# Attention with q and k in two scaled fp16 parts, two 64-row array tiles and units of half a head

## The diff under test

The two parts. q and k are scaled by a power of two found at run time from a bound on their size (the largest input magnitude times the column sums of absolute weights, plus the bias), and split into two fp16 parts each. Three products (low by high, high by low, high by high) fill 48 rows, plus a mask row and two rows for the maxima's two fp16 parts: 51 rows, in place of 100. Rows 0 to 50 and 64 to 114 hold two copies of k, and two different blocks of 512 queries, so that two matmuls stand in different 64-row tiles of the array.

The order. The unit is half a head, 1024 queries: 32 jobs in place of 16 heads. The maxima of a job are 32 chunks, taken from the ring alternately as two banks by one reduce and as one bank by another; transposes of the maxima and of the output, and late projections, take a turn of the single bank. The maxima are 16 chunks ahead of the job.

The rest. The stage that split the projections and the DRAM scratch are gone: the parts stay in SBUF, and heads are loaded from there, two buffers instead of three. The first eight heads are projected ahead of the maxima, the other eight in late turns of the ring, with GpSimd doing their split. v's bias is added after the attention, in the transposed output. Loops are unrolled. The exponential is one instruction for 1024 queries and one key tile, in both versions; the weighting by v takes four groups of 256 queries in place of 512.

The core of the diff, added lines only:

```diff
+def plan(NT, JOBS, CHUNKS, late, first_piece, leading):
+    AHEAD = 16
+    groups = []
+    count = {"order": 0, "incs": 0, "chunk": 0, "turn": 0}
+    held = {0: (None, False), 2: (None, False)}
+    def add(kind, job, at, n, bank):
+        late_kind = kind == "late"
+        if not late_kind:
+            count["incs"] += n
+        after, after_act = held[bank]
+        groups.append(Group(kind, job, at, n, bank, None if late_kind else count["order"], count["incs"], after, after_act))
+        if late_kind:
+            held[bank] = (at, True)
+        else:
+            held[bank] = (count["order"], False)
+            count["order"] += 1
+        return len(groups) - 1
+    due, late_due = [], list(late)
+    def step(aux):
+        turn = count["turn"]
+        count["turn"] = 1 - turn
+        if turn and aux:
+            kind, job, at = aux.pop(0)
+            return add(kind, job, at, 1, 2)
+        job, at = divmod(count["chunk"], CHUNKS)
+        n = min(1 if turn else 2, CHUNKS - at)
+        i = add("chunk", job, at, n, 2 if turn else 0)
+        count["chunk"] += n
+        if at + n == CHUNKS:
+            due.append([len(groups) + 4, ("max", job, 0)])
+        return i
+    def ready():
+        found = [d for d in due if d[0] <= len(groups)]
+        for d in found:
+            due.remove(d)
+        return [d[1] for d in found]
+    total = JOBS * CHUNKS
+    lead, pieces, done = [], list(range(first_piece, leading)), 0
+    want = CHUNKS + AHEAD
+    waiting = []
+    while count["chunk"] < want:
+        waiting += ready()
+        lead.append(("group", step(waiting)))
+        if pieces:
+            lead.append(("piece", pieces.pop(0)))
+    while waiting or due:
+        waiting += ready()
+        if not waiting:
+            waiting += [d[1] for d in due]
+            due.clear()
+        count["turn"] = 1
+        lead.append(("group", step(waiting)))
+    lead += [("piece", at) for at in pieces]
+    slots, late_at = {}, []
+    for j in range(JOBS):
+        places = [(kt, x) for kt in range(NT) for x in ((0, 1) if kt % 2 or kt == NT - 1 else (0,))]
+        for i, (kt, x) in enumerate(places):
+            found = []
+            if (kt, x) == (4, 0) and j:
+                waiting.append(("out", j - 1, 0))
+            if (kt, x) == (6, 0) and j and late_due:
+                waiting.append(("late", j, late_due.pop(0)))
+            goal = min(total, CHUNKS * (j + 1) + AHEAD + CHUNKS * (i + 1) // len(places))
+            while count["chunk"] < goal:
+                waiting += ready()
+                found.append(step(waiting))
+            waiting += ready()
+            if count["chunk"] >= total:
+                if kt >= 8:
+                    waiting += [d[1] for d in due]
+                    due.clear()
+                while waiting:
+                    count["turn"] = 1
+                    found.append(step(waiting))
+            slots[j, kt, x] = found
+            late_at += [(j, kt) for i in found if groups[i].kind == "late"]
+    add("out", JOBS - 1, 0, 1, 2)
+    return groups, lead, slots, late_at
...
+def attention(nc, g, name, n, out, kvT, xT, ranges, w, bias, brow, group, part, v_all, keep=None, mask_row=None, also=()):
+    sides = [(kvT, n), (xT, TOK)]
+    tiles = cut(n, P)
+    NT = len(tiles)
+    PAIRS = -(-NT // 2)
+    JOBS = 2 * NH
+    QROWS = TOK // 2
+    CH = 4
+    WIDE = -(-n // CH)
+    chunk0 = [min(c * WIDE, n - WIDE) for c in range(CH)]
+    CHUNKS = CH * QROWS // P
+    MASKROW, LOWROWS, MROWS, ROWS = 32, 33, 49, 51
+    TILE2 = 64
+    blocks = ([(0, 0, c0, cs) for c0, cs in cut(n, BANK)] + [(0, 1, c0, cs) for c0, cs in cut(TOK, BANK)]
+              + [(1, 0, c0, cs) for c0, cs in cut(n, BANK)] + [(1, 1, c0, cs) for c0, cs in cut(TOK, BANK)])
+    HALF = len(blocks) // 2
+    EARLY = HALF - 2
+    pieces = [("block", i) for i in range(HALF)] + [("value", t) for t in range(NT)] + [("block", i) for i in range(HALF, 2 * HALF)]
+    LEADING = HALF + NT
+    FULLS = 8
+    groups, lead, slots, late_at = plan(NT, JOBS, CHUNKS, list(range(LEADING, len(pieces))), EARLY, LEADING)
+    last_chunk = {gr.job: gr.order for gr in groups if gr.kind == "chunk"}
+    order_of = {(gr.kind, gr.job): gr.order for gr in groups if gr.kind in ("max", "out")}
...
+               [("q", [P, 2, QROWS], F16), ("k", [P, 2, NT * P], F16), ("v", [P, 2, NT, 2 * DH], F32),
+                ("p", [P, 2, 2, 2, BANK], F32), ("late", [P, 2, BANK], F32), ("mx", [P, 2, CHUNKS], F32), ("nm", [P, 2, CH], F32),
+                ("mparts", [P, 2, 2, CH], F16), ("mt", [4 * CH, 2, P], F16), ("o_t", [P, BANK // 2], F32), ("rs", [P, 2, CH * 2], F32),
+                ("xmax", [P, 2, KC], F32), ("xabs", [P, 2, KC], F32), ("rows", [1, 2, D], F32), ("v8", [1, 8], F32),
+                ("alpha", [P, 3], F32), ("abias", [P, 2, KC], F32)],
+               [("s", [P, 2, 2, BANK], F32), ("ring", [P, 3, BANK], F32), ("acc", [P, BANK], F32)]) as (s, b, block):
...
+        def load_keys(sp, h):
+            of = slice(h % 8 * DH, (h % 8 + 1) * DH)
+            for o in (0, TILE2):
+                sp.dma_start(b.k[o:o + DH, h % 2, 0:n], part[of, h // 8, 0, 0, 0:n]).then_inc(k_in[h % 2], 16)
+                sp.dma_start(b.k[o + DH:o + 2 * DH, h % 2, 0:n], part[of, h // 8, 0, 0, 0:n]).then_inc(k_in[h % 2], 16)
+                sp.dma_start(b.k[o + LOWROWS:o + MROWS, h % 2, 0:n], part[of, h // 8, 0, 1, 0:n]).then_inc(k_in[h % 2], 16)
+        def load_queries(sp, h, half):
+            of = slice(h % 8 * DH, (h % 8 + 1) * DH)
+            to = slice(half * BANK, (half + 1) * BANK)
+            for o, c0 in ((0, half * QROWS), (TILE2, half * QROWS + BANK)):
+                sp.dma_start(b.q[o:o + DH, h % 2, to], part[of, h // 8, 1, 0, c0:c0 + BANK]).then_inc(q_in[h % 2][half], 16)
+                sp.dma_start(b.q[o + DH:o + 2 * DH, h % 2, to], part[of, h // 8, 1, 1, c0:c0 + BANK]).then_inc(q_in[h % 2][half], 16)
+                sp.dma_start(b.q[o + LOWROWS:o + MROWS, h % 2, to], part[of, h // 8, 1, 0, c0:c0 + BANK]).then_inc(q_in[h % 2][half], 16)
+        def max_rows(sp, j):
+            sp.wait_ge(s.ring_out, order_of["max", j] + 1)
+            if j:
+                sp.wait_ge(s.m_in, 32 * j)
+            h, half = j // 2, j % 2
+            for u, o in enumerate((0, TILE2)):
+                sp.dma_start(b.q[o + MROWS:o + ROWS, h % 2, half * BANK:(half + 1) * BANK].rearrange("i (t c) -> i t c", t=CH),
+                             b.mt[2 * CH * u:2 * CH * (u + 1), j % 2, :]).then_inc(s.m_in, 16)
...
+            for j in range(JOBS):
+                max_rows(sp, j)
+                if j % 2 == 0 and j and j // 2 + 1 < NH:
+                    h = j // 2 + 1
+                    if h == 8:
+                        sp.wait_ge(s.hi, 2 * HALF - EARLY)
+                        sp.wait_ge(s.lo, 2 * HALF - EARLY)
+                    sp.wait_ge(s.scores, 2 * NT * 2 * (h - 1))
+                    load_keys(sp, h)
+                    load_queries(sp, h, 0)
+                    load_queries(sp, h, 1)
...
+            def ring_group(gr):
+                if gr.after is not None:
+                    pe.wait_ge(s.evac if gr.after_act else s.ring_out, gr.after + 1)
+                if gr.kind == "chunk":
+                    h, half = gr.job // 2, gr.job % 2
+                    if gr.at == 0:
+                        pe.wait_ge(k_in[h % 2], LOAD * (h // 2 + 1))
+                        pe.wait_ge(q_in[h % 2][half], LOAD * (h // 2 + 1))
+                    for i in range(gr.count):
+                        p, u = divmod(gr.at + i, 2)
+                        t, c = divmod(p, CH)
+                        o = TILE2 * u
+                        nc.tensor.matmul(b.ring[:, gr.bank + i, 0:WIDE], b.q[o:o + MROWS, h % 2, half * BANK + t * P:half * BANK + (t + 1) * P],
+                                         b.k[o:o + MROWS, h % 2, chunk0[c]:chunk0[c] + WIDE], start=True, stop=True).then_inc(s.ring_in, 1)
+                elif gr.kind == "max":
+                    pe.wait_ge(s.split, 2 * (gr.job + 1))
+                    nc.tensor.transpose(b.ring[0:4 * CH, gr.bank, 0:P // 2].bitcast(F16), b.mparts[:, :, :, :].rearrange("p u i t -> p (u i t)"),
+                                        g.ident_h[:, :]).then_inc(s.ring_in, 1)
+                elif gr.kind == "out":
+                    pe.wait_ge(s.acc_out, gr.job + 1)
+                    for c in range(2):
+                        mm = nc.tensor.transpose(b.ring[:, gr.bank, c * P:(c + 1) * P], b.o_t[:, c * P:(c + 1) * P], g.ident[:, :])
+                    mm.then_inc(s.ring_in, 1)
+                else:
+                    project(gr.at, b.ring[:, gr.bank, :])
+            def score(j, kt):
+                h, half, unit = j // 2, j % 2, j * NT + kt
+                rows = tiles[kt][1]
+                if kt == 0:
+                    pe.wait_ge(s.m_in, 32 * (j + 1))
+                if unit >= 2:
+                    pe.wait_ge(s.probs, unit - 1)
```

(165 more changed lines are left out.)

617 lines of the change are left out of this document (166 added, 451 removed).

## The program it belongs to

```python
# each of the five attentions, in float32; n = 2048 (self) or 1601 (cross)
q = (norm(x) @ Wq + bq).reshape(2048, 16, 16)
k = (kv @ Wk + bk).reshape(n, 16, 16)
v = (kv @ Wv + bv).reshape(n, 16, 16)
scores = einsum('qhd,khd->hqk', q, k) / sqrt(16)      # L3c: masked positions get no weight
x = x + gate * (einsum('hqk,khd->qhd', softmax(scores), v).reshape(2048, 256) @ Wp + bp)
```

## Baseline

| | |
|---|---|
| time, median of three | 4911.58 us |
| span of the profiled execution | 4910.5 us |
| TensorE matmul busy | 4651.7 us, 95% |
| VectorE busy | 3503.6 us, 71% |
| ScalarE busy | 2634.4 us, 54% |
| GpSimd busy | 113.4 us, 2% |
| DMA | 123.15 MB, mean 25 GB/s |

### Profiler output for the unedited kernel

The page is one execution under the profiler, slowest core; times in us unless marked ns, Lnnn a source line. Parts: engine busy times, 40 slices in busy tenths (PEclk is TensorE's granted clock), DMA queues, the critical chain, the costliest instruction groups (busy, mean ns, idle before and its releaser), DMA issues. The chain is left out here.

```text
span 4910.5 us, 75153 instructions
## 1 busy us (share of the span) xinstructions
PE 4651.7 (95%) x23542; PEld 1852.1 (38%) x23542; DVE 3503.6 (71%) x7086; ACT 2634.4 (54%) x3072; POOL 113.4 (2%) x165
## 2 busy tenths in 40 slices
PE   6999998999989999998999999999999998999999
PEld 3333335546553333333333334633322333333335
DVE  6888873430059898984888884289888957888861
ACT  3566672211135666675566665246666664666661
POOL 1000000000010000000000000010000001000000
PEclk9999998999999999998999999989999998999999
DMA  3000001010010000001100001010000001000000
GB/s 112 13 18 18 18 13 36 1 51 0 1 64 24 21 15 21 18 11 43 37 18 18 19 17 32 21 61 21 18 17 21 14 14 64 20 19 19 20 19 18
DMA packets 67788, 123.15 MB, mean 25 GB/s; under 512 B 22668, under 2 KB 40536, under 8 KB 67420
## 3 DMA queue, kind: packets, MB, share of 16 engines
q1 hardware_dynamic: 67420, 118.57, 7.3%
HBM read 86.07 MB, written 31.50 MB: 24 GB/s over the span
## 5 line engine op out<-in xcount | busy, mean ns | idle before, releaser
L865 DVE TENSOR_REDUCE L3sat_mx<-L3sat_ring 128x1 f32<-128x512 f32 x1024 | 666.3, 688 | 75.6 <-PE L3sat_ring L684 73.9
L865 DVE TENSOR_REDUCE L2sat_mx<-L2sat_ring 128x1 f32<-128x512 f32 x1024 | 666.3, 688 | 73.1 <-PE L2sat_ring L684 71.4
L803 ACT ACTIVATE L3sat_p<-L3sat_s 128x1024 f32<-128x1024 f32 x512 | 497.6, 1021 | 220.1 <-PE L3sat_s L652 218.8
L803 ACT ACTIVATE L2sat_p<-L2sat_s 128x1024 f32<-128x1024 f32 x512 | 497.6, 1021 | 218.9 <-PE L2sat_s L652 217.6
L865 DVE TENSOR_REDUCE L3cat_mx<-L3cat_ring 128x1 f32<-128x401 f32 (+1 forms) x1024 | 538.2, 569 | 92.1 <-PE L3cat_ring L684 86.0
L865 DVE TENSOR_REDUCE L2cat_mx<-L2cat_ring 128x1 f32<-128x401 f32 (+1 forms) x1024 | 537.4, 569 | 81.4 <-PE L2cat_ring L684 68.2
L865 DVE TENSOR_REDUCE L0at_mx<-L0at_ring 128x1 f32<-128x401 f32 (+1 forms) x1024 | 537.3, 569 | 79.4 <-PE L0at_ring L684 66.0
L803 ACT ACTIVATE L2cat_p<-L2cat_s 128x1024 f32<-128x1024 f32 (+1 forms) x416 | 405.0, 1021 | 203.9 <-PE L2cat_s L652 202.8
L803 ACT ACTIVATE L3cat_p<-L3cat_s 128x1024 f32<-128x1024 f32 (+1 forms) x416 | 405.1, 1021 | 202.3 <-PE L3cat_s L652 200.6
L803 ACT ACTIVATE L0at_p<-L0at_s 128x1024 f32<-128x1024 f32 (+1 forms) x416 | 404.9, 1021 | 196.5 <-PE L0at_s L652 195.1
L684 PE MATMUL L3sat_ring<-L3sat_k,L3sat_q 97*128 97x512 bf16 x1024 | 353.2, 388 | 7.0 <-DMA L3sat_k<-k_scr 7.0
(11 more groups left out here) (485 smaller groups left out, 5274.8 us busy)
## 6 DMA issues: line engine op xcount, KB each, us to landing
L_w<-in_L_xcond_e_w SPq DMA_DIRECT2D x3, 1536.0 KB, 12.8
q_scr<-L_part SPq DMA_DIRECT2D x2, 1536.0 KB, 7.7
L0at_q<-q_scr SPq DMA_DIRECT2D x16, 192.0 KB
k_scr<-L2s_part SPq DMA_DIRECT2D x2, 1536.0 KB, 10.5
q_scr<-L2s_part SPq DMA_DIRECT2D x2, 1536.0 KB, 8.4
L2sat_q<-q_scr SPq DMA_DIRECT2D x16, 192.0 KB
L2sat_k<-k_scr SPq DMA_DIRECT2D x16, 192.0 KB
q_scr<-L2c_part SPq DMA_DIRECT2D x2, 1536.0 KB, 7.5
```

The lines of the kernel that those rows point to most:

```text
L803: nc.scalar.activation(b.p[0:rows, buffer(r, kt), half, :].rearrange("p (c n) -> p c n", c=2), b.s[0:rows, half, :, :], ACT.Exp, scale=SCA ...
L865: nc.vector.tensor_reduce(b.mx[:, 0 if u < AHEAD else 1, t, u % CH:u % CH + 1], b.ring[:, bank, 0:cs], AX.X, ALU.max).then_inc(s.ring_out, 1)
```

## On the chip

The kernel now needs 4.3% less time.

The changed kernel takes 4697.89 us (median of four, 4690.98 to 4703.75) against 4911.38 us: a ratio of 0.9565, with a 95% interval of 0.9552 to 0.9579. That is 213 us less, where 450 were forecast.

What follows compares the result with a forecast made beforehand. Once overlapping matmuls relieve TensorE, VectorE was taken to bound the kernel. Taking 105 us off each of two self-attentions and 80 off each of three cross-attentions gave 450 us less, so 4460 us, range 4330 to 4630.

Steps and rivals of the forecast that it cites:

- TensorE sets the pace before, VectorE after: Attention stages: overlapping matmuls cut TensorE to some 34 of 45 us, VectorE bounds; a head takes about 41.5 instead of 45.4.
- The reduce over two banks: VectorE's maxima: one reduce over two banks takes 1.19 us instead of 1.30; 23 merges a head save 2.5 of 41.6.
- The ends of a self-attention: Before and after the main chunks of a self-attention: about 54 us of lead and a tail of 19.
- The main stretch: Self-attention after the lead: 976 chunks at 0.65 us, 633 us, and a tail of half a head, 19 us.
- The late projections: Self-attentions: they interrupt the ring, so 105 us was taken off each, less than 825 to 706 would give.
- the tail: End of a self-attention: half a head, 19 us, where ScalarE and TensorE alone took some 37 us more before.
- the stretch before: Self-attention of the kernel before the change, from normalised output to the tail's end: 825 us, to become 706.
- the step that failed: Three cross-attentions, with narrower reduces and 13 tiles: 80 us less in each.
- The rival way: Attention heads: row tiles run one after another, weighting costs more, TensorE needs about 49.6 us a head: about 5030 us; slower 0.06.
- the costlier weighting: Within the way to a slower kernel: weighting in 256-column pieces costs 0.7 us for four instead of 0.53.

## Looking back

### Why the kernel got faster by 213 us and not by 450

**The main cause.** Two maximum or two score matmuls, of 49 and 51 rows, stand in different row tiles of TensorE and run at the same time: a pair takes 0.39 us instead of 0.59. With pairs that cannot overlap, but at full clock, the changed kernel took 5057.5 us, 2.9% more than the kernel before; overlap is worth 360 us, 107 in each self-attention and about 49 in each cross-attention (the values in the rows differed in that kernel, and its clock was higher).

The rest of the change as a whole made the kernel 145 us slower (5057.5 against 4912.2), although it holds three savings. The first is the shorter way to the first exponential, 121 us over the five attentions by the two traces: no stage that splits projections and stores them in DRAM (in L3s the first maximum comes 35.3 us after the first normalising instruction instead of 47.2), and 48 chunks before the first exponential instead of 84 (43.4 us instead of 59.0). The second is the reduce over two banks: with each bank reduced alone the kernel took 4769.8 us, 72 more.

The third was not counted in the forecast: the loops are unrolled. Before, 12 of the 16 heads of an attention ran as four passes of a loop over three heads, and at three places of each attention, three heads apart, an engine stood still for 2.4 to 2.9 us without waiting for anything that the profile shows. One of them in L3c of the kernel before:

```profile
4282.25 1.03 PE L652 MATMUL L3cat_s<-L3cat_q,L3cat_k 100*128 100x512 bf16 x2 [2.57 <-issue]
```

Together they are 7.7, 8.3 and 8.0 us of TensorE in L2s, L3s and L3c and 7.4 and 7.5 us of VectorE in L0 and L2c, some 39 us; the changed kernel has none of them. That they are the loop's returns is read from their number and spacing; no run put the loops back.

**TensorE sets the pace before, VectorE after: right for the self-attentions.** The forecast was 41.5 us a head with a few per cent of VectorE's time waiting. At full clock the pace is 0.661 us a chunk, 42.3 us a head, with VectorE busy 47.2 of 50 us. The reduce over two banks was priced well: with it the maxima of a self-attention need 621.9 us of VectorE instead of 666.3, 2.8 us less a head, where 2.5 were forecast. But that the sizes agree is in part luck: with two instructions in place of one, and everything else as changed, VectorE needed 644.1 us, so the one instruction gives half of it, 1.4 us a head, and the other half came with the new order.

**The ends of a self-attention: put too short.** I took 54 us from the end of the normalised output to the first exponential. It was 70.2 (from 3051.8 to 3122.0 in L3s). The bound on q and k is a chain of small instructions before any projection can leave PSUM. Timeline of the changed kernel:

```profile
3059.85 0.68 DVE L803 TENSOR_TENSOR L3sat_rows<-L3sat_acc,L3sat_rows 1x512 f32<-1x512 f32 x1 [3.61 <-PE L3sat_acc L686]
...
3063.06 2.78 ACT L736 ACTIVATE L3sat_p<-L3sat_s,L3sat_abias,L3sat_alpha 128x512 f32<-128x512 f32 x4 [9.50 <-DVE L3sat_abias L819]
...
3077.96 0.61 PE L639 MATMUL L3sat_ring<-L3sat_k,L3sat_q 49*128 49x512 f16 x2 [8.68 <-DMA L3sat_q<-L3s_part]
...
3090.12 2.04 DVE L863 TENSOR_REDUCE L3sat_mx<-L3sat_ring 128x2 f32<-128x1024 f32 x2 [0.72 <-PE L3sat_ring L639]
```

ScalarE waits 9.5 us for the scale, TensorE 8.7 us for the copies into the tiles' rows, and VectorE 0.7 us in every three chunks for the values' projections between the ring's groups. The main stretch was put at 633 us of chunks and 19 of tail and took 683: 658.7 to the last maximum and 24.7 behind it. The late projections cost 10.7 (left out, it took 672.8), for which the forecast had 14 in hand (it took 105 where its sum gave 119); 0.661 us a chunk instead of 0.649 is 12 more, the tail 6. And the stretch before, read as 825 us, was 829. Each self-attention saved 75 us by the traces, where 105 were counted: 60 us of the 237 that were missing.

**The cross-attentions: the step that failed.** I put 80 us on each, with no sum behind it, only with the remark that their reduces are narrower and their key tiles 13. Each saved 17 to 25 us, 67 together: 173 of the missing 237 us are here. The guess took for granted that, once TensorE is relieved, VectorE sets the pace there as in the self-attentions. It does not. An undisturbed stretch of L3c, first of the kernel before (200 chunks), then of the changed one (140 chunks):

```profile
4150.00:4270.00 120.00, 118.74 (x704) 39.80 (x702) 107.64 (x233) 81.06 (x85) 1.08 (x3) 1.00 0.06 19
4110.00:4190.00 80.00, 67.66 (x715) 23.42 (x709) 70.71 (x116) 60.75 (x62) 1.08 (x3) 1.00 0.08 17
```

First, even undisturbed the pace only fell to 0.571 to 0.581 us a chunk, from 0.600 to 0.608. A chunk took 0.594 us of TensorE before and takes 0.483 now; of VectorE it took 0.538 and takes 0.505. Room was there: VectorE is busy 88% of that stretch, where in L2s it is 94% (282.6 of 300 us). At 94% a chunk would take 0.536 us; over 976 chunks that is 34 us for each cross-attention, an estimate from these windows.

Why both engines wait there is not settled. VectorE's three banks are 0.99 + 0.57 us of work, and TensorE's longest block, the weighting, is 1.07 us, with 0.34 us of a maximum matmul behind it. With that block parted by one group of the ring the kernel took 4663.8 us, 34 less, with 14 to 17 us off each cross-attention and 7 more on each self-attention. But the pace in undisturbed windows did not move with it (0.577 and 0.569), while TensorE's busy time there rose to 0.53 us a chunk; it moved where the clock had been low. So neither which waits it took away nor how much of the 15 us is clock is shown.

Second, late projections took 5 to 11 us of each; with none of them the kernel took 4645.6 us, 52 less.

Third, TensorE's clock falls, though this is no net loss against the kernel before. In the middle of L3c of the changed kernel the granted clock falls to half and comes back:

```profile
4185.00:4190.00 5.00, 4.43 (x51) 1.37 (x45) 4.62 (x8) 3.90 (x6) 0.36 (x1) 1.00 0.26 49
4190.00:4195.00 5.00, 4.36 (x29) 1.36 (x31) 2.84 (x5) 2.65 (x4) 0.00 (x0) 0.59 0.15 35
4195.00:4200.00 5.00, 4.27 (x30) 1.12 (x28) 3.64 (x7) 2.82 (x4) 0.00 (x0) 0.73 0.08 23
4200.00:4205.00 5.00, 4.34 (x50) 1.64 (x49) 4.08 (x10) 3.45 (x4) 0.00 (x0) 1.00 0.00 0
```

VectorE is busy 2.84 and 3.64 of 5 us there, instead of some 4.3. One weighting in that stretch:

```profile
4191.85 1.93 PE L674 MATMUL L3cat_acc<-L3cat_p,L3cat_v 128*32 128x256 f32 x16
```

It takes 1.93 us at 1.2 GHz and 1.07 at 2.4. From the first to the last exponential the mean clock is 0.96 in each cross-attention (before 0.99, 0.98 and 0.97) and 0.99 in the self-attentions, as before. The price is an estimate from the paces: in L3c 0.604 us a chunk from 4100 to 4500 with these falls against 0.575 without, 0.029 for 662 chunks, is 19 us; in L2c it is 17, in L0 12. But the kernel before had falls and pauses of its own, and the same estimate (against 0.600) gives 24 us in L3c, 16 in L2c and 9 in L0. So the cross-attentions lose about as much in this way now as they did before; it does not explain what is missing.

The balance for L3c adds up from both traces. The first exponential now comes with 48 chunks done instead of 84, so 36 more fall behind it, 22 us at 0.615; 940 chunks are 0.009 us faster, 9 us; the tail without maxima fell from 35.4 to 19.5 us. Together 22 - 9 - 16 = -3, measured -2.4. In L3s the same sum is 24 - 53 - 19 = -48, measured -47.8 (the 53 hold the three pauses of before). What the shorter lead saved in the cross-attentions is therefore partly work moved, not removed.

**The rival way.** I gave as the way to a slower kernel that row tiles would run one after another, with 5030 us. They do overlap: two 512-column matmuls take 0.39 us. With the overlap taken away the kernel took 5057.5 us, so that price was near, but by luck: the costlier weighting that I had put into it did not come (275.2 us for 4096 pieces against 274.8 for 2048), and something in the new order that I had not priced took its place.

**What stays open.** Without overlap the changed kernel has the old number of matmul columns and cheaper reduces, yet a chunk takes 0.771 us in a self-attention instead of 0.714. Which part of the new order costs this was not tried. Nor was it settled why both engines wait in an undisturbed cross-attention, what makes the clock fall there, or what the unrolled loops alone are worth.

**The exponential.** A scale read per partition makes it 91 ns longer (1113 against 1022 ns with a constant), which cost nothing that can be measured: with the constant the kernel took 4694.9 us, against 4697.9. So the exponential does not set the pace. The Trainium skill says the same of the instruction (ScalarE: Activation LUTs, What ACT_TABLE_LOAD costs): each pointer operand adds about 93 ns. This trace agrees, with 91.

### What to carry to other kernels

A contraction of at most 64 rows can run in pairs in two row tiles. Count the gain against the pace that the next engine really reaches, waits included: in the self-attentions VectorE came to 94% busy, in the cross-attentions only to 88%. Price each kind of stage from its own rows: the self-attentions gained 0.05 us a chunk and the cross-attentions half of it, and a guess without a sum for the latter was 173 of the 237 us that were missing. Look for pauses of an engine that waits for nothing, for a change of the program's form can remove them unpriced. Work taken out of a lead may only move behind it: add up chunks before and after the first result, not the lead alone.

### What the runs showed of the hardware

TensorE's clock depends on more than whether matmuls follow each other. With every maximum and score matmul in rows 0 to 50, one after another, the granted clock stood at 0.50 (1.2 GHz) for most of each cross-attention and the first quarter of each self-attention, with TensorE busy 49.97 of 50 us; with the same matmuls over rows 0 to 114 it stood at 1.00 (2.4 GHz), with TensorE busy 46.99 of 50 us. The times were 6554 to 6872 and 5057.5 us. The two kernels differ in the rows, and in the numbers in them (in the second, no maxima in the exponent); which of the two counts was not tried. The pauses that would explain a low clock are missing. In the first of these kernels, in the first cross-attention:

```profile
235.00:240.00 5.00, 4.85 (x39) 1.89 (x35) 4.06 (x8) 2.94 (x3) 0.64 (x1) 1.00 0.02 4
240.00:245.00 5.00, 5.00 (x47) 1.94 (x45) 4.11 (x6) 2.96 (x4) 0.00 (x0) 1.00 0.16 31
245.00:250.00 5.00, 4.80 (x35) 1.49 (x34) 3.58 (x6) 4.06 (x5) 0.36 (x1) 0.74 0.23 47
250.00:255.00 5.00, 5.00 (x26) 1.68 (x26) 2.49 (x4) 2.02 (x2) 0.00 (x0) 0.50 0.09 23
```

So a control that takes row tiles away by leaving half of the rows empty can measure the clock in place of the overlap.

The Trainium skill (TensorE: Matmul & The Clock Gate, What's actually happening) says that a monitor sets the clock by how busy the array has been. Busy in time alone does not tell these two kernels apart: late in L2s, both at a clock of 1.00, TensorE was busy 47.94 and 47.78 of 50 us, and yet only the first fell to 0.50 elsewhere, from 4.8 to 5.0 busy of 5 us. The measurement decides.

The falls of the clock in the cross-attentions are not tied to a pause of the engine, nor to one instruction. In L3c of the kernel before, one came with a pause of TensorE (the first row), in the changed kernel one came without (the second):

```profile
4280.00:4285.00 5.00, 2.56 (x6) 0.73 (x6) 1.02 (x3) 1.51 (x2) 0.00 (x0) 0.69 0.02 7
...
4190.00:4195.00 5.00, 4.36 (x29) 1.36 (x31) 2.84 (x5) 2.65 (x4) 0.00 (x0) 0.59 0.15 35
```

With the late projections left out, the same instructions of the first cross-attention, from 350 to 700 us, ran at a mean clock of 0.94 against 0.97, 0.609 us a chunk against 0.595. So a gain in one place of a stage was partly lost in another, by a clock that neither edit touched.
